# Routing hops moved closer to their tiles, the first expert table made two steps sooner, and half of the weight split moved from VectorE to POOL

### What is the reference?

```python
x = layernorm(x + attention(x))     # causal, top 8 scores a row, 4 x 1024 rows of 128, and a local message part
xn = rms_norm(x, norm_scale)        # x * norm_scale * rsqrt(mean(x*x) + eps)
scores_topk, idx = top_k(xn @ w_router.T, 2)           # 8 experts
weights = softmax(scores_topk)
up = moe_linear(xf, ids, w_up)      # each row with its two experts' 512 x 128 weights
u, gate = split(up, 2)
down = moe_linear(u * silu(gate), ids, w_down)
x = layernorm(sum(down * weights) + skip)
```

### Which lines change?

The hops of groups 0 to 5 come one to three steps nearer to their group, and some change their place within a step. The first table starts after step 26 instead of 28; the first eight rows are loaded in two lots of four, and wait for the row numbers alone. The rest of the up weights is made by POOL between its sends, as a plain subtraction; for that the norm scale no longer goes into the weights but into the turned rows of each expert tile. Six filler products ahead of the first beat go.

```diff
-        ROUND_LAG = 2
+        RESTS = {2: (0, 1), 3: (2, 3, 4, 5), 4: (6, 7)}
-        TOTAL_STEP = EARLY * G + 8
+        TOTAL_STEP = EARLY * G + 6
-            "rank_experts": (10, 36, 41), "names": (11, 36, 41), "choices": (11, 37, 42), "gap": (11, 43, 43), "den": (11, 44, 44),
+            "names": (11, 36, 41), "choices": (11, 37, 42), "gap": (11, 43, 43), "den": (11, 44, 44),
+        NEAR = {"normed_b": 7, "turn_xn": 8, "store_xn": 8, "route": 8, "store_route": 8, "names": 9, "choices": 9,
+                "gap": 9, "den": 9, "rank": 9, "store_rank": 9, "weights": 10, "count": 9, "position": 10}
...
-                sooner = 1 if g == EARLY - 1 and back >= 10 else 0
-                if u == (G * g + back - sooner if g < NG - 2 else last_but_one if g == NG - 2 else last):
+                if u == (G * g + NEAR.get(hop, back) if g < NG - 2 else last_but_one if g == NG - 2 else last):
...
-            sp.wait_ge(S_taba, 1)
-            for j in range(0, FIRST, OCTET):
+            sp.wait_ge(S_tabr, 1)
+            for j in range(0, OCTET, OCTET // 2):
+                load_rows(j, OCTET // 2)
+            for j in range(OCTET, FIRST, OCTET):
                 load_rows(j, OCTET)
...
-                    keep_running(6)
...
-                ac(wuph[:, at], wup[:, at], ACT.Identity, scale=cols[:, 3:4]).then_inc(S_wh, 1)
+                ac(wuph[:, at], wup[:, at], ACT.Copy).then_inc(S_wh, 1)
...
-                ac(xgh[:, j % 2, :], PS[:, 0, 0:P], ACT.Copy).then_inc(S_gs, 1)
+                ac(xgh[:, j % 2, :], PS[:, 0, 0:P], ACT.Identity, scale=cols[:, 3:4]).then_inc(S_gs, 1)
...
-            def rest_of_up(e):
-                stt(wupl[:, at], wup[:, at], cols[:, 3:4], wuph[:, at].bitcast(F32), ALU.mult, ALU.subtract).then_inc(S_wl, 1)
...
-                tt(xgl[:, j % 2, :], PS[:, 0, 0:P], xgh[:, j % 2, :].bitcast(F32), ALU.subtract).then_inc(S_gl, 1)
+                stt(xgl[:, j % 2, :], PS[:, 0, 0:P], cols[:, 3:4], xgh[:, j % 2, :].bitcast(F32), ALU.mult, ALU.subtract).then_inc(S_gl, 1)
...
+            def rest_of_up(e):
+                pool.wait_ge(S_wh, e + 1)
+                at = slice(e * PIECE, (e + 1) * PIECE)
+                gp.tensor_tensor(wupl[:, at], wup[:, at], wuph[:, at].bitcast(F32), ALU.subtract).then_inc(S_wl, 1)
+
             for g in range(NG - 2):
                 send(g)
+                for e in RESTS.get(g, ()):
+                    rest_of_up(e)
```

More of the change, by code:

```diff
@@ L197, in build @@
         S_pi = sem("position_made"); S_ds = sem("dst_written"); S_scat = [sem(f"scattered{i}") for i in range(SLOTS)]; S_nm = sem("scale_and_shift_made"); S_rr = sem("recip_rstd_made"); S_sk = sem("skip_share_made")
-        S_tot = sem("totals_made"); S_tots = sem("totals_stored"); S_tab = sem("table_step"); S_taba = sem("first_tiles_tabled"); S_tabd = sem("tables_done")
+        S_tot = sem("totals_made"); S_tots = sem("totals_stored"); S_tab = sem("table_step"); S_tabr = sem("first_rows_tabled"); S_taba = sem("first_tiles_tabled"); S_tabd = sem("tables_done")
         S_padz = sem("pad_zeroed"); S_padv = sem("pad_made"); S_padw = sem("pad_written"); S_wh = sem("up_rounded"); S_wl = sem("up_rest_made"); S_wrs = sem("router_scaled")
@@ L606, in _ @@
                 late_qkv(u)
+                for g in due(u, "turn_xn"):
+                    if g < NG - 2:
+                        turn_xn(g)
                 for g in due(u, "route"):
-                    route(g)
+                    if g >= NG - 2:
+                        route(g)
                 if u == TILES - 1:
@@ L612, in _ @@
                     turn_probs(u)
+                for g in due(u, "route"):
+                    if g < NG - 2:
+                        route(g)
                 if u == TILES:
@@ L621, in _ @@
                 for g in due(u, "turn_xn"):
-                    turn_xn(g)
+                    if g >= NG - 2:
+                        turn_xn(g)
                 if u >= TAIL_STEP:
@@ L797, in _ @@
                 for g in due(u, "store_xn"):
-                    store_xn(g)
+                    if g >= NG - 2:
+                        store_xn(g)
                 if u + 1 < TILES:
                     exps(u + 1)
+                for g in due(u, "store_xn"):
+                    if g < NG - 2:
+                        store_xn(g)
                 if u == 11:
@@ L814, in _ @@
                 for g in due(u, "normed_b"):
-                    normed(g, range(G // 2, G))
+                    if g >= NG - 2:
+                        normed(g, range(G // 2, G))
                 for g in due(u, "store_route"):
-                    store_route(g)
+                    if g >= NG - 2:
+                        store_route(g)
                 for g in due(u, "gap"):
@@ L821, in _ @@
                     store_probs(u)
+                for g in due(u, "store_route"):
+                    if g < NG - 2:
+                        store_route(g)
                 for g in due(u, "rstd"):
@@ L825, in _ @@
                     normed(g, range(G // 2))
+                for g in due(u, "normed_b"):
+                    if g < NG - 2:
+                        normed(g, range(G // 2, G))
                 if u == TOTAL_STEP:
@@ L907, in _ @@
                     basis(c - 2)
-            def rest_of_up(e):
-                dve.wait_ge(S_wh, e + 1)
-                at = slice(e * PIECE, (e + 1) * PIECE)
-                stt(wupl[:, at], wup[:, at], cols[:, 3:4], wuph[:, at].bitcast(F32), ALU.mult, ALU.subtract).then_inc(S_wl, 1)
             dve.wait_ge(S_c, 16 * CLOADS)
@@ L1108, in table_first @@
                 elif part == 10:
-                    ve.tensor_copy(rowi[:, now], rowg[:, now])
+                    ve.tensor_copy(rowi[:, now], rowg[:, now]).then_inc(S_tabr, 1)
                     follow(products(0, FIRST_WORDS))
@@ L1203, in _ @@
                 for g in due(u, "names"):
-                    if g >= NG - 2:
-                        rank_experts(g)
+                    rank_experts(g)
                     name_experts(g)
@@ L1225, in _ @@
                     store_v(5 + (u - 13) // 2, 1)
-                if ROUND_STEP + ROUND_LAG <= u < ROUND_STEP + ROUND_LAG + EXPERTS:
-                    rest_of_up(u - ROUND_STEP - ROUND_LAG)
                 for g in due(u, "variances"):
@@ L1252, in _ @@
                     scale_and_shift(g)
-                for g in due(u, "rank_experts"):
-                    if g < NG - 2:
-                        rank_experts(g)
                 for g in due(u, "den"):
```

### What does the profiler show before the change?

One profiled execution on the slowest core, in us unless ns is written; L12 is line 12 of the kernel. 1 busy time (PEld: TensorE's weight loads), 2 busy tenths in 40 slices (PEclk: granted clock), 3 DMA queues, 4 the chain that ended last, 5 costly groups with the idle time before them and its releaser, 6 DMA issues.

```text
span 328.3 us, 7264 instructions
## 1 busy us (share of the span) xinstructions
PE 273.4 (83%) x1668; PEld 209.8 (64%) x1668; DVE 248.8 (76%) x957; ACT 205.0 (62%) x556; POOL 180.3 (55%) x175
## 2 busy tenths in 40 slices
PE   7999959989997979797787899989999999993000
PEld 4555645658785757576676777768888888882000
DVE  1477777998876999989983777887777777782395
ACT  2766864668685868685855676546566656652094
POOL 0698860000036557247645655777777777776480
PEclk9999987999999979999997999999999999999555
DMA  7861000000001531001114442113444431110895
GB/s 206 292 212 49 0 1 3 0 0 2 1 16 52 206 119 41 27 17 49 36 33 100 121 121 74 59 54 114 123 116 117 130 87 56 37 52 25 293 316 159
DMA packets 26108, 28.87 MB, mean 88 GB/s; under 512 B 5061, under 2 KB 20679, under 8 KB 25684
## 3 DMA queue, kind: packets, MB, share of 16 engines
q1 hardware_dynamic: 19044, 15.19, 16.2%
q0 software_dynamic: 4880, 10.60, 10.0%
q10 hardware_dynamic: 2144, 2.62, 2.2%
HBM read 17.27 MB, written 11.58 MB: 88 GB/s over the span
## 4 chain that ended last, share of the span: by engine, by line
PE 45%; DVE 18%; issue 14%; POOL 11%; ACT 4%; DMA 4%; SPq 1%; ACTq 0%; DVEq 0%; POOLq 0%
PE PS L569 8%; PE PS L549 6%; POOL spare L1339 6%; PE PS L551 5%; PE PS L550 4%; PE PS L558 4%; PE PS L476 4%; PE PS L448 4%; POOL spare L1343 3%; DVE pr L935 2%; DMA wup<-in_muT 2%; PE PS L539 2%; PE PS L463 2%; DVE st L1275 2%; PE PS L366 1%
## 5 line engine op out<-in xcount | busy, mean ns | idle before, releaser
L1366 POOL DMA_INDIRECT buckets<-rows,posi x64 | 65.6, 1025 | 89.9 <-DVE posi L1045 72.3
L780 ACT ACTIVATE sg<-PS 128x256 f32<-128x256 f32 x71 | 27.3, 385 | 33.9 <-PE PS L551 33.5
L1379 POOL DMA_INDIRECT expert_out<-sil,xg x39 | 38.3, 983 | 18.2 <-issue 9.5
L1151 DVE TENSOR_TENSOR hh<-PS,sg 128x256 f32<-128x256 f32 x71 | 30.1, 424 | 22.1 <-ACT sg L780 21.2
L569 PE MATMUL PS<-wdn,hT 128*128 x284 | 44.2, 278 | 0.7 <-DVE sil L1170 0.6
L476 PE MATMUL PS<-vp,pT 128*128 128x128 f32 x288 | 38.8, 281 | 4.2 <-DVE xres L947 3.5
L448 PE MATMUL PS<-kT,qT 128*128 128x512 f32 (+3 forms) x96 | 39.4, 523 | 1.6 <-issue 1.6
L476 PEld LDWEIGHTS PS<-vp,pT 128*128 128x128 f32 x288 | 35.1, 194 | 6.3 <-issue 5.0
L569 PEld LDWEIGHTS PS<-wdn,hT 128*128 128x128 f32 x284 | 37.2, 191 | 1.7 <-issue 1.3
L1379 POOL DMA_INDIRECT expert_out<-pr,ex x32 | 31.4, 980 | 9.8 <-issue 7.6
L549 PE MATMUL PS<-spare,xgl 128*128 x71 | 35.5, 499 | 0.8 <-DVE hh L1151 0.2
(11 more groups left out here) (177 smaller groups left out, 632.7 us busy)
## 6 DMA issues: line engine op xcount, KB each, us to landing
xg<-buckets SPq DMA_DIRECT2D x39, 65.5 KB, 2.1
ex<-buckets SPq DMA_DIRECT2D x32, 65.5 KB, 1.9
wup<-in_wupT SPq DMA_DIRECT2D x1, 2048.0 KB, 9.7
qT<-expert_out SPq DMA_DIRECT2D x8, 256.0 KB, 6.6
kT<-expert_out ACTq DMA_DIRECT2D x8, 256.0 KB, 7.3
out<-kT SPq DMA_DIRECT2D x8, 256.0 KB, 2.4
wup<-in_muT SPq DMA_DIRECT2D x1, 1024.0 KB, 9.4
xres<-in_mu POOLq DMA_DIRECT2D x2, 512.0 KB, 5.5
```

The costliest lines, as they stand in the source:

```text
L780: ac(sg[:, j % 2, :], PS[:, 1 + j % 2, HIDDEN:2 * HIDDEN], ACT.Silu).then_inc(S_si, 1)
L1151: tt(hh[:, j % 2, :], PS[:, 1 + j % 2, 0:HIDDEN], sg[:, j % 2, :], ALU.mult).then_inc(S_h, 1)
L1366: gp.indirect_dma_start(buckets, bass.IndirectOffsetOnAxis(ap=posi[:, g % SLOTS, k, t:t + 1], axis=0), rows[:, g % SLOTS, t, k, :], None). ...
L1379: gp.indirect_dma_start(ydram, bass.IndirectOffsetOnAxis(ap=row_of(j)[:, D:D + 1].bitcast(I32), axis=0), out_of(j), None, bounds_check=PAI ...
```

### What were the times without the change?

| | before |
|---|---|
| median of 3 runs | 330.36 us (329.24 to 330.47) |
| profiled execution, its own time | 330.15 us |
| its span in the trace | 328.3 us |
| busy TensorE / VectorE / ScalarE / POOL | 273.4 / 248.8 / 205.0 / 180.3 us |
| granted TensorE clock, mean | 0.94 |

### What was expected?

VectorE was taken to pace attention from about 120 to 165 us, TensorE the expert stage. 330.4 - 3.0 - 2.4 + 1.2 = 326.2, lowered to 325.8 us for group 5's routing leaving VectorE's last steps; range 322.5 to 329.8.

### Faster or slower?

Run time went up by 5.5%.

The changed kernel takes 348.5 us (median of 4 runs, 346.7 to 349.0) against 330.2 us before: a ratio of 1.0549, 95% interval 1.0504 to 1.0594. It is 18 us slower, where 325.8 us was forecast. The ratios in this document leave out executions in a slower state that some fell into, so they can differ a little from the medians.

What follows compares the result with a forecast made beforehand.

Steps and rivals of the forecast that it cites:

- The change takes 5.9 us off VectorE; I count 3.0.: Attention, about 120 to 165 us: eight rest-of-up operations leave VectorE for POOL; 3.0 of 3.7 us on the chain gained.
- its way to a slower result: TensorE and ScalarE stall at early turns, over 1 us per group; POOL's subtractions hold VectorE: 333 us; slower had chance 0.07.
- Closer hops: 0.2 us of new waits a group, 1.2 us.: Six groups, each normed, turned, stored and routed within two steps by in-order engines: 1.2 us of new waits in all.
- The early table gives 2.4 us.: Start of expert stage: rows land before TensorE is free, so its wait from 172.66 to 175.09 goes, 2.4 us gained.
- The norm scale costs 0.: Expert tiles: the norm scale moves into two operations per tile that exist already, counted as 0 us.
- Expert stage: what starts sooner ends sooner.: Expert stage: TensorE sets its pace, busy 88.09 of 90 us at full clock, so an earlier start gives an earlier end.

### Why was the prediction wrong?

**The main cause of the slowdown is that POOL's subtractions stopped VectorE.** With the eight subtractions given back to VectorE and all else of the change kept, the kernel took about 335 us by its ratio instead of 348.5 (ratio to the kernel before 1.014 instead of 1.055). With eight such subtractions merely added to the kernel before, read by nobody, it was slower by a ratio of 1.019, 6 us. In the changed kernel five small VectorE operations that normally last 0.15 to 0.19 us lasted 1.25 to 3.52 us, each until POOL's subtraction, or the last of a row of them, was over; that is 9.5 us, and attention is 8.9 us longer than with the rests on VectorE. About 9 of the 13 us are thus shown directly; where the others lie was not found (the interval of that run leaves 10 to 17 us for the whole). The second cause, about 5 us alone, are the closer hops. A low clock at the start of the expert stage, 0.69 from 182 to 200 us in the changed kernel, costs something as well, but it came in kernels without POOL's subtractions too and is not laid to them.

Held were operations with two inputs in SBUF (a subtraction of 128 x 4, `sdif`, and a product of 128 x 8, `rh`) and operations from SBUF to SBUF with a scalar or a cast (`eden`, `rowi`). Not held was a 1.22 us removal that reads PSUM. The Trainium skill says the same in SBUF — State Buffer, section Who interferes with whom: a VectorE instruction with two SBUF inputs, beside a GpSimd instruction that reads SBUF, or one in a two-port mode, which casts and tensor_scalar can enter, contends with GpSimd for a shared port pair, and the one blocks the other for its whole length. The traces agree, with 3.52 and 5.56 us as numbers. They show besides that the price is not one subtraction but a whole row of them: in the kernel before with only POOL's subtractions and the scale on the rows added, four subtractions back to back (4.91 us) kept one operation of 0.13 us for 5.56 us, although by its record it had started 0.6 us before the first.

Step by step:

- **"The change takes 5.9 us off VectorE; I count 3.0."** Wrong, and the step that failed. The durations were right, 0.74 us each on VectorE and 1.27 us each on POOL. The step treated them as independent. It moved 5.9 us off VectorE and took 9.5 us of standing still in exchange; without the standing still the full change's attention would be 128.1 us (an estimate, 137.6 less 9.5), and with the rests on VectorE it was 128.8, so the relief was worth under 1 us and not 3.0. With POOL's subtractions and the scale but the old hops, held operations lost 9.7 us and attention grew by 9.8, so there too the 5.9 us taken off VectorE gave next to nothing. The trace of the kernel before had one row that warned: the first masked probabilities, 128 x 128, took 0.98 us beside a POOL addition of 1.26 us, and the same operation takes 0.26 to 0.28 us otherwise. VectorE's large operations beside POOL's other additions read PSUM and showed nothing. The sharing stood in the forecast only in its way to a slower result, with stalls at the early turns, and at 333 us that too was priced far below the 348.5 measured.
- **"Closer hops: 0.2 us of new waits a group, 1.2 us."** Right in kind, five times too small. With the hops alone attention took 6.4 us longer. Each of the six groups puts a chain on the path of VectorE: ScalarE norms four tiles and stores them turned, TensorE routes, ScalarE stores the scores, and VectorE, which must rank them ahead of the removal of the next step, idles up to 2.1 us (7.6 us in five of the groups, 1.1 us in the kernel before). With the ranking placed behind the removal, attention took 2.9 us less, and the kernel was level with before (1.0026 instead of 1.015). So the place in the order accounts for 2.9 of the 6.4 us; what the other 3.5 are was not taken apart.
- **"The early table gives 2.4 us."** Right in kind, but it came in only one of the four kernels with the early table. With the hops and the table alone the time from the last probabilities to the first turned rows fell from 6.45 to 4.66 us, 1.8 us. In the full change it was 6.94 us, with the rests back on VectorE 6.50, and with the ranking behind the removal 7.11: the rows were there in time, but sixteen filler products stood ahead of the last turn and took 3.56, 3.12 and 3.62 us at the low clock instead of 1.95 at the full one.
- **"The norm scale costs 0."** Wrong by about 1 us. The rounding of an expert tile's rows goes from 278 to 368 ns and the rest from 292 to 350 ns, since each now reads a scale per partition; alone this cost 1 us (ratio 1.0032, interval 1.0001 to 1.0064). In ScalarE: Activation LUTs, section What ACT_TABLE_LOAD costs, the Trainium skill puts a per-partition scale or bias at about 93 ns an instruction; the trace agrees, with 90.
- **"Expert stage: what starts sooner ends sooner."** Right: from the fourth to the last expert tile it took 111.2 us in every kernel with the old scale, whenever it began. But it began 15 us later.

The parts do not add up to the whole: the hops alone have a ratio of 1.015, POOL's part with the scale 1.0175, together 1.033, and the whole is 1.055. In attention they do, 6.4 and 9.8 us against 15.3 measured. Outside it the hops alone gained 3.0 us, POOL's part with the scale lost 1.7, and the whole lost 3.6, so 4.9 us came from their meeting: 1.6 us of it are the sixteen fillers, at nearly half clock, and the rest was not taken apart.

### What carries over to other kernels?

Before work goes from VectorE to POOL, list what VectorE does in those microseconds, and look in the trace for an operation of it that is longer than its like beside POOL's work. If its operations take two inputs from SBUF or copy within it, expect a POOL operation on SBUF data to run instead of them and not beside them, and a row of such operations to stop VectorE for the whole row (5.56 us for four here); the large operations that read PSUM kept their durations. And when a small serial chain is drawn nearer to its data, place its late-coming consumer behind the operation that the next step hangs on: in an engine that works in order the place counts, 2.9 us here, and not only the distance.

### What did the runs show of the hardware that was not expected?

- A VectorE operation that by its record had begun 0.6 us before POOL's first subtraction was still the one that lost, for all four subtractions (5.56 us). Alone it takes 0.13 us and would have been over by then; what held it in that first half microsecond is not shown. Where each POOL subtraction waited for the one before it, VectorE got in between and POOL lost as well: its second subtraction took 2.35 us beside a masked-probability operation of 1.22 us.
- ScalarE needs 90 ns more for a 128 x 128 tile when it scales by a value per partition (278 to 368 ns), and VectorE 58 ns more for the form with such a value (292 to 350 ns).
- A stretch of low clock comes around the start of the expert stage in all kernels, but on different work, and not with POOL's subtractions alone. On the first four expert tiles the mean granted clock was 0.83 in the kernel before and with the hops alone, and 0.70 or 0.71 in the four kernels with the scale on the rows. Between the last probabilities and the first turned rows it was 0.70 with the ranking behind the removal, which then had 1.00 on the first tiles, and 0.73 in the full change.
